# Products with the values in three blocks per group instead of five parts, and score chunks in runs of four, two and four

## The chip, the cores and the metric

One core of a Trainium2 chip runs the whole program. The metric is device time in microseconds: the median of the runs of a kernel, each run one execution. Before the change three runs gave 226.02 us as median, 225.61 the lowest and 228.81 the highest.

## The reference

For x of shape (4, 512, 128), float32, a block of three parts with residuals is computed: `x = x + 0.5*ffn(ln(x))`, `x = x + attention(ln(x))`, `x = x + 0.5*ffn(ln(x))`. The feed-forward has a hidden width of 512, and weights that each batch changes by a product of some of its own rows. The change touches the attention alone:

```
q, k, v = split(ln(x) @ w_attn + b_attn)          # 16 heads of 8 columns
attn = where(causal, (q @ k.T) * scale, -inf)     # 512 x 512 for each head and batch
y = softmax(attn) @ v                             # "products with the values"
out = y @ w_proj + b_proj
```

## The kernel before, in words

**Groups and steps.** The attention works through 16 groups of four heads: group t = 4b + j, with b the batch (0 to 3) and j the quarter of the heads (0 to 3). It is a pipeline of steps, one for each group. In one step TensorE issues, by an order written out by hand (`STEPS`, line 302, from the strings in lines 298 to 301; `attention`, line 1079), work of several groups at once. `LATER` (line 306) says how many steps after its scores a group's part comes.

- S0 to S9 (`scores`, line 980): the ten score chunks of this step's group, line 978, each written to a bank of a ring, and beside each the chunk E0 to E9, line 1002: the transposed scores of the group of two steps before, with its row maxima already subtracted, ready for the exponential. S and E use different halves of the rows of TensorE's array.
- V (`pv`, line 1024, matmuls in line 1036): the products with the values of the group of three steps before. Four heads stand beside each other, 32 columns of the array each. Their sums go to one bank, `y_ps`, which two groups (an even j and the odd one after it) share.
- M (`max_transposes`, line 1015, matmuls in line 1020): the row maxima of the group before, transposed.
- Y (line 1046), in the odd steps alone: the sums of a finished pair, transposed. YT (line 1053) in the step with j = 0 and PROJ (line 1063) in the step with j = 2: the last transposition and the projection of a batch.

**V.** `V_PARTS` (line 304) splits the products in five parts of (key block, first column, last column): block 0 in two halves of 256 columns, block 1 with 384 columns, block 2 with 256, block 3 with 128. Each part is four matmuls, one for each head, and each float32 matmul stands as two records in the profile, so a part is eight records. Part 0 waits until POOL has staged the values, and in odd steps until ScalarE has copied the sums of the pair before out of `y_ps` (`y_evac`, `y_out` in line 784, copy in line 787). Every part waits for POOL's causal mask of its key block (`p_masked`).

**The ring.** S, M, Y, YT and PROJ take the four banks of the ring in turn (`TURNS`, line 313; `ring_before`, line 342): each waits until what stood four turns before has been read. A chunk S has been read when VectorE has taken its row maxima (`maxima`, line 1306, line 1315: one instruction of 512 columns for S0 to S3, 384 and 128 for S4 to S7, twice 256 for S8 and S9, each followed by a read of the accumulator into `nmax`). In an even step S3 stands four turns behind S9 of the step before; in an odd step, where Y lies between S1 and S2, it stands four turns behind S0 of its own step. The order of the turns leaves V out, as V takes no bank.

**The other engines.** ScalarE takes the exponentials (`exps`, line 743, line 749), one of 512 columns for each E, from three banks: E of chunk c waits for the exponential of chunk c - 3. Between them it copies M (line 758), Y (line 797), YT (line 807) and PROJ (line 802). POOL splits the row maxima in three terms once S9's maxima are there (`split_max`, line 588, the last term in line 600), which M waits for; it also stages the values (line 607) and masks (line 619). VectorE takes a reciprocal of the denominators (line 1332) between the maxima of S3 and S4 in odd steps. SyncE loads the rows.

**The ends.** The first V stands in step 3. Before it TensorE issues two filler matmuls (`warm`, line 1069). After step 15 there are no scores left: step 16 issues E of group 14 with V of group 13, then the projection of batch 2 and `transposes(2, 0)`; step 17 issues E of group 15 with V of group 14; then V of group 15 by itself, with `transposes(2, 1)` among it (lines 1153 to 1162), and then the last feed-forward, which begins with `up(1, 0)` (line 1163, matmuls in line 905).

Of the kernel before, what the change touches and what calls it, by code (L numbers as in the profile page):

```python
# [28 lines left out]
P = 128  # L29
# [8 lines left out]
def macaron_program(nc, x, w_attn, b_attn, w_proj, b_proj, W1, b1, W2, b2, scale, out):  # L38
    B, T, C = x.shape
# [3 lines left out]
    NT = T // P  # L43
# [14 lines left out]
    with ExitStack() as ctx:  # L58
# [68 lines left out]
        v_st = sb("v_st", [P, 2, NT, 4, 32])  # L127
        PT = sb("PT", [P, 2, E_CHUNKS * 512])
# [30 lines left out]
        y_ps = PS[:, 7, :]  # L159
# [52 lines left out]
        p_masked = sem("p_masked")  # L212
# [82 lines left out]

        EVEN = "S0 S1 V0 S2 S3 V1 M S4 S5 V2 S6 S7 V3 S8 S9 V4"
        ODD = "S0 S1 V0 Y S2 S3 V1 M S4 S5 V2 S6 S7 V3 S8 S9 V4"
        FIRST = "S0 S1 V0 S2 S3 V1 M S4 S5 YT V2 S6 S7 V3 S8 S9 V4"  # L300
        THIRD = "S0 S1 V0 S2 S3 V1 M S4 S5 PROJ V2 S6 S7 V3 S8 S9 V4"
        STEPS = [order.split() for order in (FIRST, ODD, THIRD, ODD)]

        V_PARTS = ((0, 0, 256), (0, 256, 512), (1, 128, 512), (2, 256, 512), (3, 384, 512))

        LATER = {"S": 0, "V": 3, "M": 1, "Y": 4, "YT": QUADS + 1, "PROJ": QUADS + 3}

# [543 lines left out]
        def _(pe):  # L851
# [9 lines left out]
            for r in range(HB):  # L861
                last = pe.transpose(w1_ps[:, r * P:(r + 1) * P], w1_raw[:, r, :], ident[:, :])
# [17 lines left out]
            def transposes(kind, b):  # L880
                n = ln(kind, b)
                pe.wait_ge(ln_done, n + 1)
                need(pe, xT_ok, n)
                if (kind, b) == (2, 0):

                    pe.wait_ge(s_max, S_CHUNKS * NQ)
                    pe.wait_ge(p_evac, B - 2)
                if (kind, b) == (1, B - 2):

                    pe.wait_ge(gelu_done, HB * (B - 1) + 2)  # L890
                bank = tq_ps[b] if kind == 1 else t_ps[kind // 2]
# [73 lines left out]
            for r in range(HB):  # L965
                last = pe.transpose(w2_ps[:, r * P:(r + 1) * P], w2_raw[:, r * P:(r + 1) * P], ident[:, :])
# [57 lines left out]
            def pv(b, j, n):  # L1024

                t = 4 * b + j
                kblk, lo, hi = V_PARTS[n]
                if n == 0:
                    pe.wait_ge(vst_ok, t + 1)
                    if j % 2 == 0:  # L1030
                        need(pe, y_evac, pair(b, j))
                pe.wait_ge(p_masked, 4 * t + (1, 2, 4, 4)[kblk])
                for hh in range(4):
                    off, w = p_at(hh, kblk)
                    off -= kblk * P
                    last = pe.matmul(y_ps[32 * hh:32 * hh + 32, lo:hi], v_st[:, j % 2, kblk, hh, :],  # L1036
                                     PT[:, j % 2, off + lo:off + hi], start=(n == 0 and j % 2 == 0),
                                     stop=(kblk == NT - 1 and j % 2 == 1))
                if kblk == NT - 1:
                    last.then_inc(pv_done, 1)  # L1040

            def y_transposes(b, j):
# [113 lines left out]
            attention(B, [1])  # L1156
            pv(B - 1, 3, 0)
            pv(B - 1, 3, 1)
            pv(B - 1, 3, 2)
            transposes(2, 1)  # L1160
            pv(B - 1, 3, 3)
            pv(B - 1, 3, 4)
            up(1, 0)
            y_transposes(B - 1, 3)
            up(1, 1)
# [263 lines left out]
```

## Time and profile before

| what | value |
|---|---|
| median of the runs before | 226.02 us (225.61 to 228.81, 3 runs) |
| time of the profiled execution | 225.41 us |
| its span, from the first to the last instruction | 223.7 us |
| TensorE's mean granted clock, as a share of full speed | 0.99 |

A profile is one execution. Its span is shorter than its time by 1.7 us, which lie around the instructions. PE is TensorE's matmuls and PEld its weight loads, DVE is VectorE, ACT is ScalarE, POOL is GpSimd. "idle before" in square brackets is the time in which an engine did nothing ahead of an instruction, with what ended it. Ends of matmuls are modelled, so below the distance from one start to the next is used for TensorE.

### The profile page before, as it was taken

The numbers are of one execution on the slowest core, as the hardware profiler recorded it, in microseconds if no ns is written. First come the engines' busy times: TensorE is split into PE (matmuls) and PEld (weight loads), VectorE is DVE, ScalarE is ACT, GpSimd is POOL, SyncE is SP. The second block draws the span as 40 slices with busy tenths as digits, with TensorE's granted clock in tenths as the row PEclk, the third lists the DMA queues.
The fourth block names the chain that finished last, engine by engine and source line by source line (L and its number), as shares of the span: only waits on it lengthen the run. The fifth ranks groups of instructions, "written<-read, shape, count | busy, mean of one in ns | idle before, by whom it ended". The sixth has DMA issues, their size and how long they took to land.

```text
span 223.7 us, 5944 instructions
## 1 busy us (share of the span) xinstructions
PE 201.9 (90%) x1755; PEld 104.8 (47%) x1755; DVE 187.8 (84%) x770; ACT 146.3 (65%) x264; POOL 110.6 (49%) x217
## 2 busy tenths in 40 slices
PE   4899999999966989999989899899899899999993
PEld 1568757546413233424333344333333345489763
DVE  4599969879978999999999989999989957838511
ACT  2262562540578788879879789789789896931440
POOL 3445301182395686686537547645657768303000
PEclk9999999999999799999999999999999999999999
DMA  5623039645044223362202202210200050023311
GB/s 179 185 79 98 17 111 299 187 139 206 0 146 146 70 75 126 110 197 73 63 14 75 74 7 73 71 56 23 67 1 2 3 176 17 1 98 80 108 50 47
DMA packets 20899, 19.86 MB, mean 89 GB/s; under 512 B 2062, under 2 KB 19852, under 8 KB 20876
## 3 DMA queue, kind: packets, MB, share of 16 engines
q1 hardware_dynamic: 20048, 19.04, 27.2%
q10 hardware_dynamic: 828, 0.53, 0.8%
q8 instruction: 12, 0.20, 0.4%
q14 instruction: 11, 0.09, 0.1%
HBM read 12.00 MB, written 7.37 MB: 87 GB/s over the span
## 4 chain that ended last, share of the span: by engine, by line
PE 56%; DVE 18%; issue 10%; ACT 5%; POOL 4%; DMA 3%; DVEq 1%; ACTq 1%; POOLq 0%
PE PS L927 11%; PE PS L905 11%; PE PS L1036 9%; DVE PS L1315 8%; PE PS L978 7%; DVE nmax L1315 6%; PE PS L1002 4%; PE PS L893 3%; DMA scale_bc<-in_L_ffn_scale 3%; PE PS L1063 2%; PE PS L941 2%; PE PS L1020 2%; PE PS L958 1%; ACT qf L739 1%; PE PS L1053 1%
## 5 line engine op out<-in xcount | busy, mean ns | idle before, releaser
L1315 DVE CUSTOM_DVE_ANT_0 PS<-PS,causal 128x512 f32<-128x512 f32 (+3 forms) x256 | 116.1, 528 | 6.7 <-PE PS L978 6.5
L749 ACT ACTIVATE PT<-PS 128x512 f32<-128x512 f32 x160 | 86.3, 593 | 8.8 <-PE PS L1002 7.3
L619 POOL TENSOR_SCALAR_AFFINE_SELECT PT<-PT 128x512 f32<-128x512 f32 x64 | 39.6, 641 | 32.6 <-ACT PT L749 32.3
L978 PE MATMUL PS<-kb,qb 48*128 48x512 bf16 (+3 forms) x256 | 52.1, 303 | 4.0 <-DVE nmax L1315 2.0
L1036 PE MATMUL PS<-PT,v_st 128*32 128x256 f32 (+2 forms) x640 | 50.7, 393 | 2.9 <-ACT yT_raw L787 2.2
L1002 PE MATMUL PS<-qb,kb 51*128 51x128 bf16 (+3 forms) x256 | 51.4, 303 | 0.3 <-ACT PT L749 0.2
L978 PEld LDWEIGHTS PS<-kb,qb 48*128 48x128 bf16 x256 | 17.7, 94 | 40.2 <-DVE nmax L1315 21.1
L1315 DVE DVE_READ_ACCUMULATOR2_ANT nmax<- 128x1 f32 x256 | 36.4, 142 | 0.0
L927 PEld LDWEIGHTS PS<-w2e,hT 128*128 128x128 f32 x256 | 30.2, 192 | 2.2 <-issue 2.1
L927 PE MATMUL PS<-w2e,hT 128*128 128x128 f32 x256 | 31.2, 276 | 0.0
L532 POOL TENSOR_TENSOR rstd<-var_eps,mhalf 128x4 f32<-128x4 f32 x12 | 12.3, 1026 | 35.0 <-DVE var_eps L1196 31.9
L905 PE MATMUL PS<-xT,w1e 128*128 128x512 f32 x64 | 29.5, 599 | 0.0
L725 ACT ACTIVATE hT<-PS,b_cols 128x512 f32<-128x512 f32 x32 | 21.7, 688 | 11.0 <-PE PS L905 10.3
L1036 PEld LDWEIGHTS PS<-PT,v_st 128*32 128x32 f32 x640 | 13.1, 108 | 21.4 <-issue 15.9
L1002 PEld LDWEIGHTS PS<-qb,kb 51*128 51x128 bf16 x256 | 17.6, 94 | 7.6 <-ACT PT L749 3.0
L1206 DVE TENSOR_SCALAR xn<-x_sb,mv,rstd 128x128 f32<-128x128 f32 x48 | 14.4, 376 | 2.9 <-POOL rstd L532 2.7
L905 PEld LDWEIGHTS PS<-xT,w1e 128*128 128x128 f32 x64 | 11.4, 190 | 11.4 <-issue 10.7
L714 ACT ACTIVATE xT<-PS 128x512 f32<-128x512 f32 x8 | 4.8, 596 | 15.3 <-PE PS L893 15.3
L758 ACT ACTIVATE nmaxT<-PS 12x512 bf16<-12x512 bf16 x16 | 9.3, 583 | 5.4 <-PE PS L1020 5.2
L1257 DVE SCALAR_TENSOR_TENSOR x_sb<-PS,x_sb 128x512 f32<-128x512 f32 x8 | 5.5, 686 | 8.7 <-PE PS L927 8.7
L1189 DVE BATCH_NORM_STATS2 stats<-x_sb 128x6 f32<-128x128 f32 x48 | 10.4, 279 | 1.8 <-DMA x_sb<-in_L_attn_x 1.6
L1243 DVE SCALAR_TENSOR_TENSOR w2e<-even_bc,odd_s,w2T 128x128 f32<-128x128 f32 x28 | 10.5, 442 | 0.0
(106 smaller groups left out, 206.9 us busy)
## 6 DMA issues: line engine op xcount, KB each, us to landing
even_bc<-even_rows SPq DMA_DIRECT2D x7, 512.0 KB, 3.7
qb<-q_rows SPq DMA_DIRECT2D x32, 96.0 KB, 2.3
kb<-k_rows SPq DMA_DIRECT2D x32, 96.0 KB, 2.3
q_rows<-qp SPq DMA_DIRECT2D x4, 384.0 KB, 2.8
k_rows<-kp SPq DMA_DIRECT2D x4, 384.0 KB, 2.6
x_sb<-in_L_attn_x SPq DMA_DIRECT2D x4, 256.0 KB, 5.6
q_rows<-qp SPq DMA_DIRECT2D x4, 256.0 KB, 3.0
k_rows<-kp SPq DMA_DIRECT2D x4, 256.0 KB, 2.9
```

The lines of the kernel that those rows point to most:

```text
L532: pool.tensor_tensor(rstd[:, n % 2, :], var_eps[:, n % 2, :], mhalf[:, :], ALU.pow).then_inc(ln_rstd, 1)
L619: pool.affine_select(out=part, in_=part, compare_op=ALU.is_ge, fill=0.0, base=0, pattern=[[0, 4], [1, P]], channel_multiplier=-1).then_inc ...
L725: act.activation(hT[:, g % 2, i, :], h_bank(g, i), ACT.Gelu, bias=b_cols[:, i:i + 1]).then_inc(gelu_done, 1)
L749: act.activation(PT[:, j % 2, c * 512:(c + 1) * 512], e_bank(j, c), ACT.Exp).then_inc(exp_done, 1)
L905: pe.matmul(h_bank(g, i), w1e[:, g % 2, i * P:(i + 1) * P], xT[:, g % 2, :]).then_inc(h_done, 1)
L927: last = pe.matmul(bank[:, t * P:(t + 1) * P], hT[:, g % 2, i, t * P:(t + 1) * P], w2e[:, g % 2, i * P:(i + 1) * P], start=(f == 1 and i = ...
L978: return pe.matmul(dst, rows_of(qb, hh, j, ROWS)[:, i * P:w], rows_of(kb, hh, j, ROWS)[:, 0:w])
L1002: return pe.matmul(e_bank(j2, c)[:, off:off + w], rows_of(kb, hh, j2, ROWS + 3)[:, kblk * P:(kblk + 1) * P], rows_of(qb, hh, j2, ROWS + 3) ...
L1036: last = pe.matmul(y_ps[32 * hh:32 * hh + 32, lo:hi], v_st[:, j % 2, kblk, hh, :], PT[:, j % 2, off + lo:off + hi], start=(n == 0 and j % ...
L1206: last = dve.tensor_scalar(xn[:, b, i, :], src[:, b * NT + i, :], mv[:, n % 2, i, 0:1], rstd[:, n % 2, i:i + 1], ALU.subtract, ALU.mult)
L1243: last = dve.scalar_tensor_tensor(out=rows(w2e[:, g % 2, :]), in0=e[:, i, :].rearrange("p (q r) -> p r q", r=4), scalar=odd_s[:, g % 2, 4 ...
L1315: return dve.tensor_tensor_reduce(out=src, in0=src, in1=causal[:, T - src.shape[1]:T], scale=-1.0, scalar=-NEG, op0=ALU.add, op1=ALU.min, ...
```

## The change

`V_PARTS` becomes `V_BLOCKS`: key block 0 in one piece of 512 columns (V0), block 1 with 384 (V1), and blocks 2 and 3 together (V2). V0 comes behind S3, V1 where the part of block 1 stood before, and V2 at the end of the step, so that scores come in runs of four, two and four. In odd steps Y now comes ahead of V0. The order of the turns of the ring stays as it was. At the end `transposes(2, 1)` stands between V1 and V2 of the last group, where it stood behind the part of block 1.

```diff
-        EVEN = "S0 S1 V0 S2 S3 V1 M S4 S5 V2 S6 S7 V3 S8 S9 V4"
-        ODD = "S0 S1 V0 Y S2 S3 V1 M S4 S5 V2 S6 S7 V3 S8 S9 V4"
-        FIRST = "S0 S1 V0 S2 S3 V1 M S4 S5 YT V2 S6 S7 V3 S8 S9 V4"
-        THIRD = "S0 S1 V0 S2 S3 V1 M S4 S5 PROJ V2 S6 S7 V3 S8 S9 V4"
+        FIRST = "S0 S1 S2 S3 V0 M S4 S5 YT V1 S6 S7 S8 S9 V2"
+        ODD = "S0 S1 Y S2 S3 V0 M S4 S5 V1 S6 S7 S8 S9 V2"
+        THIRD = "S0 S1 S2 S3 V0 M S4 S5 PROJ V1 S6 S7 S8 S9 V2"
...
-        V_PARTS = ((0, 0, 256), (0, 256, 512), (1, 128, 512), (2, 256, 512), (3, 384, 512))
+        V_BLOCKS = (((0, 0),), ((1, P),), ((2, 2 * P), (3, 3 * P)))
...
-                pe.wait_ge(p_masked, 4 * t + (1, 2, 4, 4)[kblk])
-                for hh in range(4):
...
+                pe.wait_ge(p_masked, 4 * t + (1, 2, 4)[n])
+                for kblk, lo in V_BLOCKS[n]:
+                    for hh in range(4):
+                        off, w = p_at(hh, kblk)
+                        off -= kblk * P
+                        last = pe.matmul(y_ps[32 * hh:32 * hh + 32, lo:T], v_st[:, j % 2, kblk, hh, :],
+                                         PT[:, j % 2, off + lo:off + T], start=(n == 0 and j % 2 == 0),
+                                         stop=(kblk == NT - 1 and j % 2 == 1))
+                if n == 2:
...
             pv(B - 1, 3, 0)
             pv(B - 1, 3, 1)
+            transposes(2, 1)
             pv(B - 1, 3, 2)
-            transposes(2, 1)
-            pv(B - 1, 3, 3)
-            pv(B - 1, 3, 4)
```

## Rows read from the trace of the kernel before

**Rows 1.** The page: busy time of each engine, share of the span, instructions.
```profile
PE 201.9 (90%) x1755; PEld 104.8 (47%) x1755; DVE 187.8 (84%) x770; ACT 146.3 (65%) x264; POOL 110.6 (49%) x217
```

**Rows 2.** Windows: length; busy PE, PEld, DVE, ACT, POOL (instructions); clock; DMA share, GB/s.
```profile
104.00:119.11 15.11, 13.65 (x161) 5.53 (x160) 14.63 (x66) 12.74 (x26) 7.67 (x19) 1.00 0.17 50
...
175.00:188.50 13.50, 13.50 (x159) 6.25 (x157) 9.43 (x37) 11.34 (x22) 9.87 (x15) 1.00 0.23 80
```

**Rows 3.** Timeline of VectorE: start, length; its waits in even steps, YT, PROJ.
```profile
116.09 0.57 DVE L1315 CUSTOM_DVE_ANT_0 PS<-PS,causal 128x384 f32<-128x384 f32 x1 [0.48 <-PE PS L978]
...
131.83 0.57 DVE L1315 CUSTOM_DVE_ANT_0 PS<-PS,causal 128x384 f32<-128x384 f32 x1 [0.98 <-PE PS L978]
```

**Rows 4.** The chain that ended last: V parts of 256, 128 columns, four in a row.
```profile
177.11 0.57 PE PS L1036 x8
...
178.24 0.36 PE PS L1036 x8
...
185.30 1.86 PE PS L1036 x32
```

**Rows 5.** Timeline of TensorE, step 9 (odd): V0, S3, V1, M, S4.
```profile
118.80 0.64 PE L1036 MATMUL PS<-PT,v_st 128*32 128x256 f32 x8 [0.54 <-ACT yT_raw L787]
...
120.19 0.38 PE L978 MATMUL PS<-kb,qb 48*128 48x512 bf16 x1
120.49 0.64 PE L1036 MATMUL PS<-PT,v_st 128*32 128x256 f32 x8
120.95 0.39 PE L1020 MATMUL PS<-ident_b,nmax_p 128*12 128x128 bf16 x4
121.27 0.33 PE L978 MATMUL PS<-kb,qb 48*128 48x384 bf16 x1
```

**Rows 6.** Timeline of TensorE, step 8 (even): S3, M, S6.
```profile
111.55 0.39 PE L978 MATMUL PS<-kb,qb 48*128 48x512 bf16 x1 [0.25 <-DVE nmax L1315]
...
112.98 0.38 PE L1020 MATMUL PS<-ident_b,nmax_p 128*12 128x128 bf16 x4 [0.40 <-POOL nmax_p L600]
...
115.51 0.33 PE L978 MATMUL PS<-kb,qb 48*128 48x384 bf16 x1
```

**Rows 7.** Timeline of VectorE: S0 of step 8; S0, S1, reciprocal, S4 of step 9.
```profile
111.35 0.73 DVE L1315 CUSTOM_DVE_ANT_0 PS<-PS,causal 128x512 f32<-128x512 f32 x1
...
119.11 0.73 DVE L1315 CUSTOM_DVE_ANT_0 PS<-PS,causal 128x512 f32<-128x512 f32 x1
...
119.76 0.73 DVE L1315 CUSTOM_DVE_ANT_0 PS<-PS,causal 128x512 f32<-128x512 f32 x1
...
121.80 0.35 DVE L1332 RECIPROCAL rden<-w_raw 128x32 f32<-128x32 f32 x1
122.06 0.54 DVE L1315 CUSTOM_DVE_ANT_0 PS<-PS,causal 128x384 f32<-128x384 f32 x1
```

**Rows 8.** Timeline of ScalarE, step 16: exponentials 6 to 9.
```profile
177.20 2.06 ACT L749 ACTIVATE PT<-PS 128x512 f32<-128x512 f32 x4
```

**Rows 9.** Timeline of TensorE in the tail: E6 and E7, E8 and E9, PROJ, `up(1, 0)`.
```profile
176.71 0.40 PE L1002 MATMUL PS<-qb,kb 51*128 51x384 bf16 x4
...
177.61 0.63 PE L1002 MATMUL PS<-qb,kb 51*128 51x256 bf16 x4
...
178.52 1.16 PE L1063 MATMUL PS<-wproj,yT 128*128 128x128 f32 x8
...
188.47 3.70 PE L905 MATMUL PS<-xT,w1e 128*128 128x512 f32 x8
```

**Rows 10.** Windows in step 3, columns as in rows 2.
```profile
74.50:75.00 0.50, 0.50 (x10) 0.15 (x8) 0.50 (x5) 0.50 (x2) 0.29 (x1) 0.50 0.68 191
...
76.00:76.50 0.50, 0.50 (x12) 0.20 (x9) 0.50 (x3) 0.36 (x1) 0.42 (x2) 1.00 0.00 0
```

**Rows 11.** Timeline of TensorE, step 3: V0, S2.
```profile
74.45 1.08 PE L1036 MATMUL PS<-PT,v_st 128*32 128x256 f32 x8
75.47 0.60 PE L978 MATMUL PS<-kb,qb 48*128 48x512 bf16 x1
```

More of the change, by code:

```diff
@@ L1026, in pv @@
                 t = 4 * b + j
-                kblk, lo, hi = V_PARTS[n]
                 if n == 0:
@@ L1031, in pv @@
                         need(pe, y_evac, pair(b, j))
-                pe.wait_ge(p_masked, 4 * t + (1, 2, 4, 4)[kblk])
-                for hh in range(4):
[L1034 to L1039, printed above, removed]
+                pe.wait_ge(p_masked, 4 * t + (1, 2, 4)[n])
[7 more added lines that the diff above has]
+                if n == 2:
                     last.then_inc(pv_done, 1)
```

## The prediction

> **What bounds the kernel now.** I read the page's engine table first, then windows over pairs of steps, then VectorE's waits, then the timelines of one odd and one even step, and last the tail. The page puts PE at 90% and DVE at 84% of the span [rows 1], which does not say which of them bounds the attention. The windows do: in the two steps from 104.00 to 119.11 VectorE is busy 14.63 of 15.11 us and TensorE 13.65 [rows 2]. VectorE's only waits there are for S6, 0.48 us in an even step with YT and 0.98 us in one with PROJ [rows 3], each twice, 2.9 us in all. So from step 3 to step 15 VectorE's row maxima set the pace, and work taken from TensorE is worth nothing unless it takes away one of those waits. After the last maxima it is the other way round: from 175.00 to 188.50 TensorE is busy 13.50 of 13.50 us [rows 2], and what is late there is late at the end.
>
> **The change: TensorE's work.** In the chain a part of 256 columns takes 0.57 us, one of 128 takes 0.36, and four parts in a row with 128 + 256 + 256 + 384 = 1024 columns take 1.86 [rows 4]. That is 0.21 us for each 128 columns and 0.15 for each part that stands alone (8 x 0.21 + 0.15 = 1.83, near 1.86). Before, a group pays 10 x 0.21 + 5 x 0.15 = 2.85 us; after, with the same 1280 columns in three pieces, 10 x 0.21 + 3 x 0.15 = 2.55. So 0.30 us of TensorE's time goes in each group, 4.8 us in all 16, and with it 8 matmul records and 8 weight loads of a group (PEld is busy 47% [rows 1], beside the matmuls). No row shows 512 columns in one matmul of this kind: from below 4 x 0.21 + 0.15 = 0.99, from above two parts of 256, 1.14. The row shows a lower price for a part just ahead of M, 0.46 from the start of V1 to that of M [rows 5], so V0 in its new place holds M up by 0.46 + 0.42 = 0.88 at least and 0.57 + 0.46 = 1.03 at most; I take the middle.
>
> **Odd steps.** V0 in odd steps waited for ScalarE's copy until 118.80 [rows 5]; that wait now stands at Y, behind which S2 and all later parts queue, but Y starts at the same 118.80 and S2 has no use of earlier time, as the next limit is S3. S3 may be issued when S0's maxima are taken. A wait of this kind ends 0.20 us after VectorE goes on to the next maxima: in step 8 S3 starts at 111.55 and VectorE began S0 at 111.35 [rows 6, 7]. In step 9 that gives 119.76 + 0.20 = 119.96. Before, V0 had stood ahead of it, S3 came at 120.19, and only a part of 256 columns lay between S3 and M. Now the whole of V0 lies there, and TensorE has nothing to fill its wait ahead of S3. Counting on: V0 at 119.96 + 0.30 (120.49 - 120.19) = 120.26, M 0.88 to 1.03 later, S4 another 0.32 later (121.27 - 120.95), so S4 at 121.46 to 121.61, where it was 121.27. VectorE gets a chunk of this kind 0.58 us after it is issued (S6: 115.51 to 116.09 [rows 3, 6]), so at 122.04 to 122.19, that is 2.93 to 3.08 after it began S0. It took S4 at 122.06, 2.95 after [rows 7]. Cost: -0.02 to +0.13, I take 0.05, in four steps of this shape (9, 11, 13, 15): 0.2 us. In steps 5 and 7 VectorE is free earlier, after 4 x 0.65 + 0.26 = 2.86 (0.65 from S0 to S1, 0.26 from the reciprocal to S4 [rows 7]): 0.14 each, 0.3. Step 3 has no reciprocal, so VectorE is free after 2.60, and 0.33 to 0.48 is lost: 0.4. Sum for the odd steps: 0.9 us. The reciprocal is thus the cover of this edit; where it is missing the wait shows. Bounds: 7 x -0.02 = -0.1 below, and 4 x 0.13 + 2 x 0.22 + 0.48 = 1.4 above.
>
> **Even steps.** S3 starts 0.20 after VectorE begins S0, V0 0.30 later, and M could go 0.50 + 0.88 to 1.03 = 1.38 to 1.53 after S0. M waits for POOL's split of the maxima until 112.98 - 111.35 = 1.63 after it [rows 6, 7]. V0 is hidden in that wait, with 0.1 us to spare. From M on the order is S4, S5, YT or PROJ, key block 1, S6, as before: the waits of 0.48 and 0.98 stay. Behind S6 the part of block 2 no longer stands between S7 and S8; VectorE is then two chunks behind TensorE, so this is no gain and no loss. V2's end also decides when ScalarE may copy the sums, but ScalarE's own exponentials 6 to 9 end as late. Sum 0.
>
> **The tail.** With no scores left, TensorE runs in E and V alone, and here the part of block 2 had given ScalarE time. In step 16 E6 starts at 176.71 and E8 at 177.61 [rows 9], 0.90 apart: 0.33 for E6 and E7 and 0.57 for the part. Without it E8 starts at 177.04, but E9 must wait for exponential 6, one of four in 2.06 us from 177.20 on [rows 8]: 177.72 at the earliest. E8 and E9 took 178.52 - 0.36 - 177.61 = 0.55 together [rows 4, 9], so E9 ends at 178.00, and V2 with 3 x 0.21 + 0.15 = 0.78 at 178.78. PROJ started at 178.52 [rows 9], so it is 0.26 or a little more late, with what the merging saves already in it; I take 0.3. Step 17 has the same wait before E9; I take 0.3 again. Sum 0.6, and it reaches `up(1, 0)` at 188.47 [rows 9], since TensorE has no slack before it [rows 2]. Bounds: -0.6 if neither wait comes and 0.30 is saved twice; +0.9 if step 17 also waits at E3, which Y and V0 no longer part from E0. The last group's V had its parts in a row already, and `transposes(2, 1)` moves past nothing new: 0.
>
> **Sum.** 0.9 + 0 + 0.6 = 1.5 us more. Against the profiled execution's 225.41 us (span 223.7) that is 226.9; that execution was 0.6 below the median of the runs, 226.02, so the median is forecast at 227.5.
>
> **Rivals.**
> First, on the other side: TensorE's saving is passed on. If 0.30 us in each step lets S6 come early enough, VectorE's 2.9 us of waits go, and the tail saves 0.6: 226.0 - 3.5 = 222.5 us, faster. It decides at S6 of the even steps, which would have to start 0.5 to 1.0 us earlier against VectorE's S0. For it: TensorE is busy 90% there, close to a bound, and each part that stands alone pays 0.15 [rows 4]. Against it: S6 follows from M, and M from POOL. The Trainium skill speaks for this rival: its page TensorEngine Tiling (Array Packing), section Tiling Modes, says that a change of tiling mode drains TensorE, and V in columns among scores in rows changes it at each part. By that rule the four fewer changes in a step are a gain wherever TensorE bounds.
>
> Second: the clock. TensorE was granted 0.50 in step 3 and 1.00 from 76.00 on [rows 10]; these are 1.2 and 2.4 GHz. V0 had kept it at work for 1.02 us from 74.45 to 75.47 [rows 11], and now it waits there for VectorE. If the clock rises later, V0 at half clock takes 2 x (1.02 - 0.15) + 0.15 = 1.89 in place of 1.0, M and S4 some 0.4 more: 1.3 us on top, 228.8. For it: the new gap. Against it: the scores on both sides of the gap are still work. The Trainium skill's page TensorE: Matmul & The Clock Gate, Part 1, says that the throttled state is the default and activity releases it, which would be this rival's cause.
>
> Third: nothing shows. Odd steps at their lower bound and waits in the tail that come out as large as what is saved: 226.0, give or take 0.8. For it: all terms above are below 0.5 us. Against it: seven steps have to come out at one end.
>
> Fourth: the merging saves nothing, V0 costs 1.14 and V2 0.93. Then odd steps cost their upper 1.4 and the tail 0.9, 228.3; this is the upper end of the forecast's own range, 226.8 to 228.6.
>
> **Chances.** Forecast with the fourth 0.44, first 0.18, second 0.14, third 0.19, something else 0.05. A difference of 2%, 4.5 us, is about what a measurement of this kernel tells from no change. Faster by that needs 221.5, beyond the first rival's sum: 0.04. Slower by that needs 230.5, the second and fourth together: 0.06. Within: 0.90. The range leaves out part of the first rival and the end of the second: 223.8 to 229.4.
>
> **What would show it.** Right: V0 near 0.99 us; in odd steps S4 issued some 0.3 us later against VectorE's S0, VectorE's S4 at 2.95 to 3.05 after S0, and a wait ahead of S4 in step 3; waits of 0.48 and 0.98 at S6 unchanged; E9 waiting for ScalarE in steps 16 and 17. Wrong: waits at S6 gone or shorter, PROJ of the tail earlier against the last maxima than before, or the clock rising at another place.

## The result and the profile after

Four runs of the changed kernel have a median of 229.69 us (228.73 to 230.29), four of the kernel before 226.56 us (225.61 to 228.81). The ratio is 1.0132, with a 95% interval of 1.0085 to 1.0178: slower by 3.1 us, where 1.5 us were forecast. The median of before stood at 226.02 when the forecast was made; a fourth run moved it to 226.56. Ratios here and below leave out slow runs, those more than 1.5% above the fastest of the same kernel, while medians and ranges are of all runs. The profiled execution of the changed kernel took 229.09 us, its span is 227.4 us against 223.7, and TensorE's mean granted clock is 0.984 against 0.990.

In the profiles of the changed kernel and of most experiments the line numbers differ by up to three from those of before: 977 and 978 are S, 1001 and 1002 E, 1035 and 1036 V, 1019 and 1020 M, 1312 and 1313 the maxima.

The page's engine table of the kernel after answers to [rows 1]:

```profile
PE 200.8 (88%) x1627; PEld 104.4 (46%) x1627; DVE 187.4 (82%) x770; ACT 145.6 (64%) x264; POOL 110.0 (48%) x217
```

128 matmul records went, 8 in each of 16 groups, as forecast, and TensorE's busy time fell by 1.1 us. Nothing of that says where the time went. The starts of S0's maxima on VectorE do, as VectorE paces the steps. From each to the next, in us, read off VectorE's timelines of the two kernels:

| step | before | after | difference |
|---|---|---|---|
| up to S0 of step 3 | 74.84 | 75.04 | +0.20 |
| 3 | 7.18 | 9.07 | +1.89 |
| 4 | 7.37 | 7.60 | +0.23 |
| 5 and 7 | 7.39, 7.39 | 7.50, 7.51 | +0.11, +0.12 |
| 6, 8, 10, 12, 14 | 7.18, 7.76, 8.27, 7.77, 8.26 | 7.17, 7.76, 8.27, 7.76, 8.26 | -0.02 together |
| 9, 11, 13 | 7.48, 7.46, 7.47 | 7.58, 7.50, 7.58 | +0.10, +0.04, +0.11 |
| 15, up to M of step 16 | 8.87 | 8.90 | +0.03 |
| tail, M of step 16 to `up(1, 0)` | 13.78 | 14.64 | +0.86 |

The sum is 3.67 of the span's 3.7 us. The first 0.20 are there before any changed instruction has run: VectorE's first wait for the rows of x is 1.87 us after and 1.64 us before. Half of all the loss stands in one step, step 3. VectorE's S0 of steps 3 and 4, before and then after:

```profile
74.84 0.73 DVE L1315 CUSTOM_DVE_ANT_0 PS<-PS,causal 128x512 f32<-128x512 f32 x1
...
82.02 0.73 DVE L1315 CUSTOM_DVE_ANT_0 PS<-PS,causal 128x512 f32<-128x512 f32 x1
```

```profile
75.04 0.74 DVE L1312 CUSTOM_DVE_ANT_0 PS<-PS,causal 128x512 f32<-128x512 f32 x1
...
84.11 0.74 DVE L1312 CUSTOM_DVE_ANT_0 PS<-PS,causal 128x512 f32<-128x512 f32 x1
```

**Step 3.** Windows of step 3 of the kernel after, columns as in [rows 2], beside [rows 10]:

```profile
74.00:76.00 2.00, 1.04 (x6) 0.21 (x4) 2.00 (x10) 1.10 (x3) 1.53 (x5) 0.50 0.65 185
76.00:78.00 2.00, 2.00 (x10) 0.33 (x9) 1.78 (x6) 1.12 (x2) 1.30 (x5) 0.50 0.00 0
78.00:80.00 2.00, 2.00 (x20) 0.94 (x19) 0.65 (x3) 1.19 (x3) 0.99 (x1) 0.50 0.00 0
80.00:82.00 2.00, 1.83 (x24) 0.62 (x16) 1.90 (x11) 1.34 (x3) 0.00 (x0) 0.96 0.02 6
```

The granted clock stays at 0.50, the lower of its two levels (1.2 of 2.4 GHz), until 80 us. Before it was at 1.00 from 76.00 on [rows 10]. In the third window VectorE is busy 0.65 of 2.00 us: for once the pacing engine stands still. TensorE's timeline of the same stretch, beside [rows 11]: S1, S2, S3, V0, M, S4.

```profile
73.72 0.60 PE L977 MATMUL PS<-kb,qb 48*128 48x512 bf16 x1
...
75.25 0.60 PE L977 MATMUL PS<-kb,qb 48*128 48x512 bf16 x1 [0.92 <-DVE nmax L1312]
...
75.90 0.60 PE L977 MATMUL PS<-kb,qb 48*128 48x512 bf16 x1
...
76.43 1.93 PE L1035 MATMUL PS<-PT,v_st 128*32 128x512 f32 x8
78.14 0.63 PE L1019 MATMUL PS<-ident_b,nmax_p 128*12 128x128 bf16 x4
78.71 0.50 PE L977 MATMUL PS<-kb,qb 48*128 48x384 bf16 x1
```

Where V0 stood before, TensorE now has an idle 0.92 us ahead of S2. Then all of V0 lies between S3 and M and takes 78.14 - 76.43 = 1.71 us at the lower clock, where step 9 has 0.89 (below), and M another 0.57, where step 9 has 0.32. S4 comes that much later, and VectorE's timeline shows who waits. Its waits in step 3 and in steps 8 and 10:

```profile
79.35 0.57 DVE L1312 CUSTOM_DVE_ANT_0 PS<-PS,causal 128x384 f32<-128x384 f32 x1 [1.56 <-PE PS L977]
...
118.63 0.57 DVE L1312 CUSTOM_DVE_ANT_0 PS<-PS,causal 128x384 f32<-128x384 f32 x1 [0.48 <-PE PS L977]
...
134.48 0.57 DVE L1312 CUSTOM_DVE_ANT_0 PS<-PS,causal 128x384 f32<-128x384 f32 x1 [0.98 <-PE PS L977]
```

The first is S4 of step 3, 1.56 us that the kernel before does not have. The other two are S6 in an even step with YT and in one with PROJ: 0.48 and 0.98 us, to the hundredth those of [rows 3]. Step 4 inherits part of the delay: POOL reaches `split_max` late, after a conversion of 1.16 us that began at 84.06, and VectorE waits 0.32 us once more, at 87.17.

**An odd step, 9.** TensorE: Y, S3, V0, M, S4, beside [rows 5].

```profile
121.20 0.65 PE L1045 MATMUL PS<-ident,yT_raw 128*128 128x128 f32 x4 [0.32 <-ACT yT_raw L786]
...
122.51 0.39 PE L977 MATMUL PS<-kb,qb 48*128 48x512 bf16 x1 [0.26 <-DVE nmax L1312]
...
122.90 1.06 PE L1035 MATMUL PS<-PT,v_st 128*32 128x512 f32 x8
123.79 0.39 PE L1019 MATMUL PS<-ident_b,nmax_p 128*12 128x128 bf16 x4
124.11 0.33 PE L977 MATMUL PS<-kb,qb 48*128 48x384 bf16 x1
```

And VectorE in the same step: S0, the reciprocal, S4, beside [rows 7].

```profile
121.65 0.74 DVE L1312 CUSTOM_DVE_ANT_0 PS<-PS,causal 128x512 f32<-128x512 f32 x1
...
124.24 0.36 DVE L1329 RECIPROCAL rden<-w_raw 128x32 f32<-128x32 f32 x1
124.68 0.57 DVE L1312 CUSTOM_DVE_ANT_0 PS<-PS,causal 128x384 f32<-128x384 f32 x1
```

S4 is issued 124.11 - 121.65 = 2.46 us after VectorE began S0, where it was 2.16, and VectorE takes it 3.03 us after S0, where it was 2.95. From the start of V0 to that of M lie 0.89 us.

**The tail.** TensorE in steps 16 and 17: M; E6 to E8; E9; PROJ; E9 of step 17; `up(1, 0)`. Beside [rows 9].

```profile
177.50 0.39 PE L1019 MATMUL PS<-ident_b,nmax_p 128*12 128x128 bf16 x4 [0.46 <-POOL nmax_p L599]
...
179.52 0.61 PE L1001 MATMUL PS<-qb,kb 51*128 51x384 bf16 x6
180.66 0.39 PE L1001 MATMUL PS<-qb,kb 51*128 51x256 bf16 x2 [0.53 <-ACT PT L748]
...
181.77 1.16 PE L1062 MATMUL PS<-wproj,yT 128*128 128x128 f32 x8
...
188.16 0.39 PE L1001 MATMUL PS<-qb,kb 51*128 51x256 bf16 x2 [0.23 <-ACT PT L748]
...
192.14 1.13 PE L904 MATMUL PS<-xT,w1e 128*128 128x512 f32 x2
```

M of step 16 before, from which [rows 9] go on:

```profile
174.69 0.39 PE L1020 MATMUL PS<-ident_b,nmax_p 128*12 128x128 bf16 x4 [0.83 <-POOL nmax_p L600]
```

E9 waits for ScalarE in both steps, 0.53 and 0.23 us. M to PROJ takes 4.27 us, where it took 3.83; PROJ to `up(1, 0)` 10.37, where it took 9.95. So the two steps lose 0.44 and 0.42 us. ScalarE's exponentials 6 to 9 of step 16, beside [rows 8], still run without a break:

```profile
180.01 2.06 ACT L748 ACTIVATE PT<-PS 128x512 f32<-128x512 f32 x4
```

The first of the four ends near 180.01 + 2.06/4 = 180.53, and E9 starts 0.13 us behind it.

### The profile page after: what moved, and what is told of

Same layout as the page of the kernel before. It is cut to its first block, busy times and chain, and to the rows that moved or that the text cites. A ratio compares the mean times of both kernels' runs of the same rounds, so it can differ in the third digit from the quotient of the medians.

```text
span 227.4 us, 5690 instructions
## 1 busy us (share of the span) xinstructions
PE 200.8 (88%) x1627; PEld 104.4 (46%) x1627; DVE 187.4 (82%) x770; ACT 145.6 (64%) x264; POOL 110.0 (48%) x217
## 3 DMA queue, kind: packets, MB, share of 16 engines
HBM read 12.00 MB, written 7.37 MB: 85 GB/s over the span
## 4 chain that ended last, share of the span: by engine, by line
PE 59%; DVE 18%; issue 9%; ACT 7%; DMA 3%; POOL 2%; DVEq 1%; ACTq 1%; POOLq 0%
PE PS L1035 12%; PE PS L926 11%; PE PS L904 11%; PE PS L977 8%; DVE PS L1312 8%; DVE nmax L1312 6%; PE PS L1001 4%; DMA scale_bc<-in_L_ffn_scale 3%; PE PS L892 3%; ACT PT L748 2%; PE PS L1062 2%; PE PS L940 2%; PE PS L1019 2%; PE PS L957 1%; ACT qf L738 1%
## 5 line engine op out<-in xcount | busy, mean ns | idle before, releaser
L748 ACT ACTIVATE PT<-PS 128x512 f32<-128x512 f32 x160 | 85.4, 598 | 8.7 <-PE PS L1001 7.6
L977 PE MATMUL PS<-kb,qb 48*128 48x512 bf16 (+3 forms) x256 | 53.1, 306 | 10.1 <-DVE nmax L1312 7.5
L1001 PE MATMUL PS<-qb,kb 51*128 51x128 bf16 (+3 forms) x256 | 52.3, 306 | 2.1 <-ACT PT L748 2.0
L1035 PE MATMUL PS<-PT,v_st 128*32 128x128 f32 (+3 forms) x512 | 45.1, 450 | 0.0
L977 PEld LDWEIGHTS PS<-kb,qb 48*128 48x128 bf16 x256 | 18.4, 94 | 43.5 <-DVE nmax L1312 24.0
L1312 DVE DVE_READ_ACCUMULATOR2_ANT nmax<- 128x1 f32 x256 | 37.4, 146 | 0.0
L1035 PEld LDWEIGHTS PS<-PT,v_st 128*32 128x32 f32 x512 | 12.0, 109 | 13.3 <-issue 8.8
```

The costliest lines, as they stand in the source:

```text
L748: act.activation(PT[:, j % 2, c * 512:(c + 1) * 512], e_bank(j, c), ACT.Exp).then_inc(exp_done, 1)
L977: return pe.matmul(dst, rows_of(qb, hh, j, ROWS)[:, i * P:w], rows_of(kb, hh, j, ROWS)[:, 0:w])
L1001: return pe.matmul(e_bank(j2, c)[:, off:off + w], rows_of(kb, hh, j2, ROWS + 3)[:, kblk * P:(kblk + 1) * P], rows_of(qb, hh, j2, ROWS + 3) ...
L1035: last = pe.matmul(y_ps[32 * hh:32 * hh + 32, lo:T], v_st[:, j % 2, kblk, hh, :], PT[:, j % 2, off + lo:off + T], start=(n == 0 and j % 2 ...
L1312: return dve.tensor_tensor_reduce(out=src, in0=src, in1=causal[:, T - src.shape[1]:T], scale=-1.0, scalar=-NEG, op0=ALU.add, op1=ALU.min, ...
```

## The experiments

The experiments come in four sets, each with runs of the kernel before on the same chip (medians 226.36, 227.07, 227.24 and 227.21 us; the last set is x12_mixed alone). Ratios are to that kernel, with 95% intervals; the changed kernel has 1.0132. Diffs are against the changed kernel and leave out what only makes room for the new order. The first four ask for each term by itself: the clock, the place of V0 in step 3, the tail, the width of the pieces.

**x1_fill: work in the gap of step 3.** Two filler matmuls, whose result nothing reads, go between S1 and S2 of step 3.

```diff
-            attention(0, [3])
+            attention(0, [3], {(3, "S1"): lambda: warm(7, True)})
```

> The changed kernel with two filler matmuls between S1 and S2 of step 3, where TensorE now has nothing to do; nothing else differs. Clock theory: the gap there keeps the granted clock at 0.50 until 80; filled, it rises near 76 as before the change, step 3 (VectorE's S0 of step 3 to its S0 of step 4) takes 7.5 to 7.7 us instead of 9.07, and the time falls by 1.4 to 1.5, to about 228.2. Rival: V0's length and place alone make M late in step 3, whatever the clock does: step 3 stays near 9 us and the time at 229.7.

Measured: 228.91 us, 1.0095 [1.0062, 1.0129]. Windows of step 3, columns as in [rows 2]:

```profile
74.00:76.00 2.00, 2.00 (x8) 0.24 (x4) 2.00 (x11) 1.08 (x2) 1.58 (x4) 0.50 0.64 196
76.00:78.00 2.00, 1.98 (x12) 0.44 (x11) 1.93 (x6) 1.20 (x2) 1.25 (x5) 0.50 0.00 0
78.00:80.00 2.00, 2.00 (x20) 0.92 (x19) 0.50 (x3) 1.04 (x2) 1.15 (x2) 0.50 0.00 0
```

The gap is filled, TensorE is shown busy in 5.98 of 6.00 us, and the clock stays at 0.50 all the same; step 3 takes 8.99 us. So the idle 0.92 us ahead of S2 cannot be all that keeps the clock down, as the second rival had it. One profile does not settle it, though: six of the twelve runs had a mean clock of 0.992 or more, and none of the four of the changed kernel had.

**x2_step3: V0 back behind S1, in step 3 alone.** Whole and 512 wide, at the place where the first half stood before.

```diff
+        SPECIAL = {(0, 3): "S0 S1 V0 Y S2 S3 M S4 S5 V1 S6 S7 S8 S9 V2".split()}
...
-                    for what in STEPS[j]:
+                    for what in (SPECIAL.get((b, j)) if isinstance(b, int) else None) or STEPS[j]:
```

> The changed kernel with V0, 512 columns wide, between S1 and S2 in step 3 alone. Clock theory: step 3 takes 7.2 us as before the change and the time falls by 1.9, to about 227.8. Rival (the clock's rise falls where it falls, by chance): step 3 stays near 9 us. Between the two: the clock rises early but V0 in one piece costs something even here, 7.3 to 7.6.

Measured: 226.97 us, 1.0019 [0.9988, 1.0051]: one step's order gives back most of the loss. Windows:

```profile
74.00:76.00 2.00, 2.00 (x12) 0.22 (x12) 2.00 (x9) 0.79 (x2) 1.49 (x5) 0.50 0.55 165
76.00:78.00 2.00, 2.00 (x24) 0.73 (x24) 1.72 (x7) 1.34 (x3) 0.63 (x3) 0.79 0.00 0
```

The clock rises within the second window; step 3 takes 7.57 us and step 4 7.18. Eleven of the twelve runs had a mean clock of 0.989 or more. The tail is the changed kernel's, 14.63 us.

**x3_tail: steps 16 and 17 in pairs.** V0 behind S1 and V2 between S7 and S8 in these two steps alone, so that there is something ahead of E9 again.

```diff
+        SPECIAL = {(4, 0): "S0 S1 V0 S2 S3 M S4 S5 YT V1 S6 S7 V2 S8 S9".split(), (4, 1): "S0 S1 V0 Y S2 S3 M S4 S5 V1 S6 S7 V2 S8 S9".split()}
```

> The changed kernel with steps 16 and 17 alone in pairs again: V0 behind E1, V2 between E7 and E8. Theory (runs of four E leave TensorE waiting for ScalarE): the waits ahead of E9 go, and from M of step 16 to up(1, 0) it takes 13.5 to 13.8 us instead of 14.64, as TensorE also keeps 0.15 us for each part merged; the time falls by 0.9 to 1.1, to about 228.7. Rival: the tail is bound by ScalarE's exponentials and copies in any order, and the wait goes to another place: 14.4 or more, no change in time.

Measured: 229.10 us, 1.0102 [1.0071, 1.0134]. TensorE in the tail: M, E8 and E9, `up(1, 0)`.

```profile
178.60 0.39 PE L1020 MATMUL PS<-ident_b,nmax_p 128*12 128x128 bf16 x4 [0.91 <-POOL nmax_p L600]
...
181.73 0.41 PE L1002 MATMUL PS<-qb,kb 51*128 51x256 bf16 x4
...
192.30 1.98 PE L905 MATMUL PS<-xT,w1e 128*128 128x512 f32 x4
```

E8 and E9 stand in a row without a wait, and M to `up(1, 0)` takes 13.70 us, 0.94 less than in the changed kernel. The tail's loss is the place of the blocks, V2's above all, as the wait that went stood behind it; V0 moved too, and was not tried by itself. The whole time shows little of it, since this profile's step 3 took 9.73 us, with the clock at 0.50 from 75 until 82 us, and no run had a mean clock above 0.985.

**x4_five: the new places, the old widths.** Five parts, of which V0 and V1 (key block 0) and V3 and V4 (blocks 2 and 3) stand in a row.

```diff
-        ODD = "S0 S1 Y S2 S3 V0 M S4 S5 V1 S6 S7 S8 S9 V2"
+        ODD = "S0 S1 Y S2 S3 V0 V1 M S4 S5 V2 S6 S7 S8 S9 V3 V4"
...
-        V_BLOCKS = (((0, 0),), ((1, P),), ((2, 2 * P), (3, 3 * P)))
+        V_PARTS = ((0, 0, 256), (0, 256, 512), (1, 128, 512), (2, 256, 512), (3, 384, 512))
...
```

> Five parts as before the change, but at the places of the three blocks, V0 and V1 in a row behind S3, V3 and V4 in a row behind S9. Theory (the place does it, not the width, as parts in a row pay the 0.15 us once): the same as the changed kernel within 0.5 us, 229.2 to 230.2, and V0 with V1 take 0.99 to 1.03 us together. Rival (each matmul has its own price): 0.15 us more in each odd step and in the tail, 230.5 to 231.5.

Measured: 228.91 us, 1.0109 [1.0055, 1.0163]. TensorE in step 9, the two halves of block 0 and M:

```profile
122.73 1.07 PE L1036 MATMUL PS<-PT,v_st 128*32 128x256 f32 x16
123.62 0.39 PE L1020 MATMUL PS<-ident_b,nmax_p 128*12 128x128 bf16 x4
```

Two halves in a row need 0.89 us up to M, as much as one piece of 512 columns. The tail is 14.64 us in both. So wider matmuls show no gain of their own; what the change does, its places do. In step 3 TensorE waits 1.14 us ahead of S2, the clock is at 0.50 from 75.6 to 79.1 us, and the step takes 8.61 us.

The next four ask what keeps the clock down, and whether another order keeps the new widths without the loss.

**x5_early: fillers in step 2.** Five filler matmuls ahead of step 2, three behind its S7, where TensorE has slack; the order of step 3 stays.

```diff
-                for n in range(2):
+                for n in range(count):
...
+            warm(7, False, 5)
...
+                               (2, "S7"): lambda: warm(7, True, 3),
```

> The changed kernel with filler matmuls in step 2, five ahead of TensorE's wait for the last q and three behind S7, so that it is at work in the gaps ahead of the place where the granted clock falls. Clock theory: if the clock then stays at 1.00 through step 3, that step takes 7.5 to 7.7 us (0.4 more than before the change, for V0's place) instead of 8.6 to 9.7, and the time is 1.4 us below the changed kernel's, a ratio near 1.007 to the kernel before. Rival: V0's place alone costs the 1.9 us, and step 3 stays near 9 us with the clock at 1.00. If the clock falls all the same, the run tells nothing of it.

Measured: 228.47 us, 1.0066 [1.0028, 1.0103]. Windows of step 3:

```profile
74.00:76.00 2.00, 0.61 (x4) 0.19 (x4) 2.00 (x9) 1.16 (x3) 1.55 (x5) 1.00 0.62 184
76.00:78.00 2.00, 2.00 (x26) 0.87 (x28) 1.94 (x7) 1.38 (x4) 1.54 (x4) 1.00 0.00 0
```

In this profile the clock is 1.00 until the last matmuls, as the means say of five of the twelve runs (0.998 or more); the others lie between 0.984 and 0.992. Step 3 takes 7.34 us and step 4 7.41, in place of 9.07 and 7.60; the other steps and the tail (14.64) are as in the changed kernel. The same order with V0 between S3 and M costs 0.16 us at the full clock, and 1.89 where the clock is at half until 80 us. All that is left of the loss in this profile, 7.34 - 7.18 in step 3, 0.04 in step 4, 0.5 in the odd steps and 0.86 in the tail, is 1.6 us. The fastest runs of the set say the same, 226.78 us against 225.17.

**x6_odd: V0 behind S1 in all odd steps.** What x2_step3 does in one step.

```diff
-        ODD = "S0 S1 Y S2 S3 V0 M S4 S5 V1 S6 S7 S8 S9 V2"
+        ODD = "S0 S1 V0 Y S2 S3 M S4 S5 V1 S6 S7 S8 S9 V2"
```

> The changed kernel with V0, 512 columns wide, behind S1 and ahead of Y in all odd steps; even steps and the tail's runs of four stay. Theory (V0's place in odd steps costs 0.1 us each and 1.5 to 1.9 in step 3): steps 5, 7, 9, 11, 13 take 7.37 to 7.48 us as before the change instead of 7.50 to 7.60, step 3 about 7.6, and the time falls by about 2.0 us, a ratio near 1.005. Rival (the odd steps' 0.1 us come from the runs of four around them or from V0's width): they stay at 7.50 to 7.60.

Measured: 230.14 us, 1.0144 [1.0104, 1.0185]: no better. In the profile steps 3 and 4 take 7.18 us each, at the full clock, but the clock is at 0.50 from 188 to 191.5 us, under the last group's V, and the tail takes 16.74 us in place of 14.64. This hides what step 3 gave back, and whether the order moved the lower clock there or chance did, the run does not tell. What the order itself does stands in the steps 9, 11 and 13: they take 7.76 us, more than with V0 behind S3. TensorE in step 9: V0, Y, S2.

```profile
119.32 1.07 PE L1035 MATMUL PS<-PT,v_st 128*32 128x512 f32 x8 [0.32 <-ACT yT_raw L786]
120.31 0.66 PE L1045 MATMUL PS<-ident,yT_raw 128*128 128x128 f32 x4
120.90 0.39 PE L977 MATMUL PS<-kb,qb 48*128 48x512 bf16 x1
```

VectorE's answer to it, the maxima of S2:

```profile
121.48 0.70 DVE L1312 CUSTOM_DVE_ANT_0 PS<-PS,causal 128x512 f32<-128x512 f32 x1 [0.27 <-PE PS L977]
```

V0 waits for ScalarE's copy, then 0.99 us of V0 and 0.59 of Y lie ahead of S2, and VectorE runs dry there. The expectation had left this wait out.

**x7_pairs and x8_even: three blocks among pairs of scores.** In both V0 stands behind S1; x7_pairs has V2 between S7 and S8 in all steps, x8_even in the odd steps alone, with V1 behind S7 and V2 behind S9 in the even ones.

```diff
-        FIRST = "S0 S1 S2 S3 V0 M S4 S5 YT V1 S6 S7 S8 S9 V2"
+        FIRST = "S0 S1 V0 S2 S3 M S4 S5 YT V1 S6 S7 V2 S8 S9"
-        ODD = "S0 S1 Y S2 S3 V0 M S4 S5 V1 S6 S7 S8 S9 V2"
+        ODD = "S0 S1 V0 Y S2 S3 M S4 S5 V1 S6 S7 V2 S8 S9"
-        THIRD = "S0 S1 S2 S3 V0 M S4 S5 PROJ V1 S6 S7 S8 S9 V2"
+        THIRD = "S0 S1 V0 S2 S3 M S4 S5 PROJ V1 S6 S7 V2 S8 S9"
```

That is x7_pairs. x8_even has the same odd steps, and in the even ones:

```diff
+        FIRST = "S0 S1 V0 S2 S3 M S4 S5 YT S6 S7 V1 S8 S9 V2"
...
+        THIRD = "S0 S1 V0 S2 S3 M S4 S5 PROJ S6 S7 V1 S8 S9 V2"
```

> Three blocks, but all scores in pairs: V0 behind S1, V1 where it was, V2 between S7 and S8, everywhere. Theory: the odd steps as in the run before, and the tail from M of step 16 to up(1, 0) near 13.7 us; the change's whole loss is gone but for 0.4 us in step 3, a ratio of 1.000 to 1.003. The merged blocks' 0.30 us of TensorE in each step bring nothing, as VectorE paces; VectorE's waits ahead of S6 stay at 0.48 and 0.98. Rival (TensorE's saving is passed on): those waits shrink, a ratio of 0.985 to 0.995.

> As the kernel with all scores in pairs, but in even steps V1 stands behind S7 and V2 behind S9, so that nothing but YT or PROJ lies between S5 and S6. Theory (the wait ahead of S6 is V1's 0.78 us in the line between M and S6): the wait with YT goes from 0.48 to 0, that with PROJ from 0.98 to 0.2, 2.5 us less in all, and the time lands 2 us below the kernel before, a ratio of 0.988 to 0.993. Rival (S6 follows POOL and the ring, not V1): the waits stay and so does the time, a ratio of 1.000 to 1.003; or the wait moves to S8.

Measured: x7_pairs 231.06 us, 1.0179 [1.0127, 1.0230]; x8_even 228.94 us, 1.0064 [1.0020, 1.0107]. VectorE's maxima of S2 in an odd step of x7_pairs:

```profile
124.49 0.70 DVE L1312 CUSTOM_DVE_ANT_0 PS<-PS,causal 128x512 f32<-128x512 f32 x1 [0.62 <-PE PS L977]
```

VectorE's maxima of S6 in a PROJ step of x8_even, and of S2 in the odd step after it:

```profile
134.32 0.57 DVE L1312 CUSTOM_DVE_ANT_0 PS<-PS,causal 128x384 f32<-128x384 f32 x1 [0.20 <-PE PS L977]
...
139.43 0.70 DVE L1312 CUSTOM_DVE_ANT_0 PS<-PS,causal 128x512 f32<-128x512 f32 x1 [0.64 <-PE PS L977]
```

With V1 behind S7 the even steps lose their waits at S6: 7.18 us in place of 7.76 with YT, 7.49 in place of 8.27 with PROJ. But in both kernels the odd steps wait 0.35 to 0.64 us at S2, where x6_odd waits 0.27, and they take 7.85 to 8.14 us. As in x6_odd, all of V0 and Y lie ahead of S2 and wait for ScalarE's copy. V2 ahead of E8 and E9 may delay that copy further in x7_pairs; in the even steps of x8_even V2 stands behind S9, so there it is not V2. The times hold one thing more: both profiles have the clock at 0.50 at 9 to 14 us, long before the first V (x7_pairs at 67 to 71 too), and S0 of step 3 comes at 77.29 and 76.91 us in place of 75.04. At a mean clock of 1.000 two runs of x8_even took 226.65 and 226.69 us. For x7_pairs neither theory's number came out, but its tail, 13.69 us, did; the gain of x8_even's even steps came as expected, its time did not.

The third set, and x12_mixed behind it, put together what had held.

**x9_halves: block 0 in halves again, in odd steps alone.** V3 and V4 are its halves, at the places where they stood before; all else is the changed kernel.

```diff
-        ODD = "S0 S1 Y S2 S3 V0 M S4 S5 V1 S6 S7 S8 S9 V2"
+        ODD = "S0 S1 V3 Y S2 S3 V4 M S4 S5 V1 S6 S7 S8 S9 V2"
...
+        V_BLOCKS = (((0, 0, T),), ((1, P, T),), ((2, 2 * P, T), (3, 3 * P, T)), ((0, 0, 256),), ((0, 256, T),))
```

> The changed kernel with key block 0 in two halves of 256 columns in odd steps alone, at their old places behind S1 and behind S3; even steps and the tail's order as changed. Theory (the change's loss in odd steps is that all of V0 lies between S3 and M, or ahead of S2, where halves fill both gaps): step 3 about 7.2 us where the clock is up by 76, steps 5 and 7 at 7.40, 9, 11 and 13 at 7.40 to 7.48; 2.0 to 2.4 us below the changed kernel, a ratio of 1.002 to 1.005, the rest being the tail's 0.9. Rival (the runs of four S6 to S9 delay the odd steps): 7.50 to 7.60 stays.

Measured: 227.20 us, 1.0020 [0.9983, 1.0057]. The odd steps take 7.18 (step 3, with the lower clock at 65 to 69 us instead) and 7.38 to 7.39 us, a little less than before, the even steps are as they were, and the tail is 14.63. What the new place of V0 costs in odd steps is gone with it.

**x10_best and x11_bestfill.** The halves of x9_halves, the tail in pairs as in x3_tail but with these halves, and in even steps V1 and V2 behind S9, with PROJ behind S7; x11_bestfill adds the fillers of x5_early.

```diff
-        THIRD = "S0 S1 S2 S3 V0 M S4 S5 PROJ V1 S6 S7 S8 S9 V2"
+        THIRD = "S0 S1 S2 S3 V0 M S4 S5 S6 S7 PROJ S8 S9 V1 V2"
```

> Halves in odd steps as in the run before it; even steps S6 to S9 in a run ahead of V1 and V2, with PROJ behind S7; the tail's two steps in pairs. Theory: VectorE's waits of 0.48 and 0.98 us ahead of S6 go (2.9 us) and come back nowhere, as ScalarE's exponentials end earlier and with them the copy that V and Y of the next step wait for; even steps 7.18 to 7.3, the tail from M of step 16 to up(1, 0) near 13.7; a ratio of 0.984 to 0.990. Rival (the wait moves on, as it did to S2 when V1 went behind S7): S2 of the odd steps is late by 0.3 to 0.6 and the ratio is 0.995 to 1.002.

> The run before with the filler matmuls in step 2 as well. Theory: with halves in step 3 the low clock costs that step little, so the clock held up is worth 0 to 0.4 us; the same ratio within 0.3%. Rival (the low clock costs in steps 1 to 4 wherever it falls): 0.5 to 1 us less.

Measured: x10_best 229.13 us, 1.0122 [1.0066, 1.0178]; x11_bestfill 229.52 us, 1.0143 [1.0086, 1.0200], with step 3 at 7.18 us. VectorE in an odd step of x10_best, S0 and S2:

```profile
137.85 0.70 DVE L1313 CUSTOM_DVE_ANT_0 PS<-PS,causal 128x512 f32<-128x512 f32 x1 [0.98 <-PE PS L978]
...
139.87 0.70 DVE L1313 CUSTOM_DVE_ANT_0 PS<-PS,causal 128x512 f32<-128x512 f32 x1 [0.61 <-PE PS L978]
```

The waits of the even steps at S6 are gone and stand in the odd steps: for the 0.48 us with YT there are 0.41 at S2, and for the 0.98 with PROJ these 0.98 at S0 and 0.61 at S2, as V1 and V2 in a row now lie ahead of them, behind PROJ. That is what x10_best's rival describes, but the ratio lies above its 0.995 to 1.002. Part of the rest is the clock: it was at 0.50 from 103 to 107 us in both profiles, and steps 6 and 7 took 8.37 and 8.38 us in x10_best and 8.59 and 8.16 in x11_bestfill. Between the two kernels the ratio differs by 0.2%, as x11_bestfill's theory had it.

**x12_mixed: V1 behind S7 in even steps, halves in odd steps, the tail in pairs.**

```diff
-        FIRST = "S0 S1 S2 S3 V0 M S4 S5 YT V1 S6 S7 S8 S9 V2"
-        ODD = "S0 S1 Y S2 S3 V0 M S4 S5 V1 S6 S7 S8 S9 V2"
-        THIRD = "S0 S1 S2 S3 V0 M S4 S5 PROJ V1 S6 S7 S8 S9 V2"
+        FIRST = "S0 S1 S2 S3 V0 M S4 S5 YT S6 S7 V1 S8 S9 V2"
+        ODD = "S0 S1 V3 Y S2 S3 V4 M S4 S5 V1 S6 S7 S8 S9 V2"
+        THIRD = "S0 S1 S2 S3 V0 M S4 S5 PROJ S6 S7 V1 S8 S9 V2"
+        SPECIAL = {(4, 0): "S0 S1 V3 S2 S3 V4 M S4 S5 YT V1 S6 S7 V2 S8 S9".split(), (4, 1): "S0 S1 V3 Y S2 S3 V4 M S4 S5 V1 S6 S7 V2 S8 S9".split()}
```

> Halves of key block 0 in odd steps; in even steps V0 whole behind S3, V1 behind S7 and V2 behind S9; the tail's two steps in pairs. Theory: in even steps nothing but YT or PROJ lies between S5 and S6, so VectorE's waits there go to 0 and 0.2 (2.5 us less), and as V1 still ends ahead of E9's exponential, the copy of the sums comes as early against VectorE as before; only behind PROJ S2 of the next step is late by 0.3 to 0.4. The tail near 13.7. Sum 1.5 to 2.0 us below the kernel before, a ratio of 0.991 to 0.995. Rival (what even steps save comes back as a wait at S2 of the odd step, as in the two runs that moved V1 and V2): 0.997 to 1.004.

Measured: 224.79 us (223.38 to 225.26), 0.9893 [0.9846, 0.9940]: faster than both kernels. VectorE's maxima of S6 in step 10 and of S2 in step 11:

```profile
132.53 0.57 DVE L1313 CUSTOM_DVE_ANT_0 PS<-PS,causal 128x384 f32<-128x384 f32 x1 [0.20 <-PE PS L978]
...
137.21 0.70 DVE L1313 CUSTOM_DVE_ANT_0 PS<-PS,causal 128x512 f32<-128x512 f32 x1 [0.21 <-PE PS L978]
```

Steps 8 to 14 take 7.18, 7.55, 7.49, 7.70, 7.18, 7.56 and 7.48 us, 2.3 us less in all than before, and the tail 13.45, 0.3 less; from S0 of step 15 to M of step 16 it takes 9.10, 0.2 more.

This profile has the low clock in step 3 too, which hides part of the gain and shows something else. Windows of step 3:

```profile
76.00:78.00 2.00, 2.00 (x16) 0.82 (x16) 1.78 (x6) 1.18 (x3) 1.29 (x5) 0.50 0.00 0
78.00:80.00 2.00, 2.00 (x16) 0.46 (x12) 1.51 (x8) 1.61 (x3) 0.99 (x1) 0.50 0.01 3
```

Up to S7 step 3 has here the order and the pieces of the kernel before, with a half of block 0 ahead of S2 and no gap there. The clock is at 0.50 from 73.4 to 80 us all the same, as in the changed kernel, and the step takes 8.62 us, 1.44 more than before. So a lower clock until 80 us in place of 76 costs 1.44 us with the old places as well, and all of V0 behind S3 adds 0.45 to it (9.07).

**The clock over many runs.** Each run has its mean granted clock, which helps to tell the order's price from the clock's. Of the runs that the ratios use, the lowest time at a mean of 0.998 or more, and the range of those at 0.982 to 0.985, in us:

| kernel | at 0.998 or more | at 0.982 to 0.985 |
|---|---|---|
| before, first set | 225.11 | 227.05 to 227.29 |
| after | none | 228.73 to 230.29 (all four) |
| x1_fill | 226.99 | 228.71 to 229.55 |
| x2_step3 | 226.41 | 229.02 (one run) |
| x5_early | 226.78 | none |
| x9_halves | 225.55 | 227.44 to 227.84 |
| x12_mixed | 223.38 | 224.98 to 225.09 |

At the full clock the changed order, as x1_fill and x5_early have it, costs 226.8 to 227.0 against 225.1: 1.7 to 1.9 us. The rest of the 3.1 us goes with the clock: all four runs of the changed kernel are at 0.982 to 0.984, while of the 29 runs of before in the first set 17 are at 0.989 or more. The order of step 3 has a part in that. x2_step3 and x3_tail differ from the changed kernel in step 3 alone and in the tail alone; of their twelve runs each, in the same set, 11 and 0 are at 0.989 or more.

## Why the prediction was right or wrong

**The step that failed is step 3 in the part on the odd steps.** It was priced like the other odd steps, at the full clock, as 0.4 us for want of a reciprocal. It lost 1.89 us, and 0.23 more in step 4. The price at the full clock was not too low: x5_early shows 0.16. What failed was to leave the clock out of the sum, in a rival with a chance of 0.14, when [rows 10] had the lower level in just this step and [rows 11] had V0 as the long piece of work beside it. Beside step 3 of x12_mixed, 1.44 of the 1.89 us are the lower clock until 80 us and 0.45 the place of V0 under it. The second rival's size was near: it counted on V0 at 1.89 and 1.3 us on top, and V0's start to M's took 1.71. The range, up to 229.4, took in that rival's 228.8, but not together with a tail near its bound, the start's 0.20 and the 0.54 by which the median of before had moved. Two bounds were added up wrongly, without a part in the miss: for the odd steps the lower one is 4 x -0.02 + 2 x 0.07 + 0.33 = 0.4 by its own terms and not -0.1, and the forecast's own range ends at 228.6 in one place and 228.3 in another.

**Why the clock stays low so long is open.** The rival blamed the gap that V0 leaves ahead of S2. Three profiles speak against the gap as the whole cause: x1_fill filled it and stayed at 0.50 until 80 us, x12_mixed never had it and did the same, and x4_five has it and came back 3.5 us after the clock fell. Over the runs the place of V0 matters even so: a mean clock of 0.989 or more is in 11 of 12 runs of x2_step3, in 6 of 12 of x1_fill and in 1 of 22 of the kernels with step 3 as in the change or its places (after, x3_tail, x4_five). A mean does not tell where the lower clock stood. The Trainium skill, page TensorE: Matmul & The Clock Gate, Part 1, says that the throttled state is the default and that activity releases it; the profile of x5_early agrees, with 1.00 in step 3 behind its added work, while x1_fill shows TensorE busy 5.98 of 6.00 us at 0.50. What decides it in a single execution was not found.

**Merging** was right in size: 128 records gone, and V0 holds M up by 0.89 us (forecast 0.88 to 1.03; it lies at the lower end). In step 9 the distances from each piece of V to the next instruction add up to 2.73 us before and 2.47 after, so 0.26 of the 0.30 went. TensorE's busy time, modelled and with more of the lower clock in it, fell by only 1.1 of the 4.8 us that the sum had for all groups. x4_five adds that the 0.15 us for each part are saved by standing in a row, without any wider piece.

**The other odd steps** came out at 0.10, 0.04, 0.11 and 0.03 us (forecast 0.05 each) and 0.11 and 0.12 (forecast 0.14): 0.51 in sum for 0.48. That the sum is so close is partly luck, as the single steps miss by up to 0.06 either way. S4 was issued 0.30 us later and taken 3.03 us after S0, as described. x9_halves confirms the cause: with the halves back, the loss in these steps is gone.

**The even steps** came out at 0, with waits of 0.48 and 0.98 unchanged. The first rival, that TensorE's saving is passed on there, fell as the prediction argued: S6 follows M, and M follows POOL. The Trainium skill, page TensorEngine Tiling (Array Packing), section Tiling Modes, says that a change of tiling mode drains TensorE; the 0.15 us for each lone part agree with that, but no even step became shorter for the fewer changes. What the waits want is that less stands ahead of S6: x8_even and x12_mixed moved V1 behind S7, and the step with YT fell to 7.18 us.

**The tail** was the right mechanism with too small a number: 0.44 and 0.42 us for 0.3 and 0.3, within the bound of 0.9. In step 16 the sum had let E9 start the moment that exponential 6 ends; it started 0.13 us later. x3_tail confirms the places as the cause: with both blocks back among the pairs, the tail takes 0.94 us less.

**Nothing shows** and **the merging saves nothing** both fell: the first by the interval of the ratio, the second by V0's 0.89.

## What to carry to other kernels

In a kernel that another engine paces, a saving on TensorE pays only where it shortens what stands ahead of a wait: here fewer, wider pieces cost 3.1 us with what the clock added, and one piece moved behind the chunks that VectorE waited for, with the small pieces kept where they fill TensorE's own waits and the tail in pairs, gained 2.4. A long piece among short ones is best put where TensorE would wait anyway, and not between a released bank and the next one that the pacing engine wants. Where a profile shows the lower clock in a stretch that the change touches, price that stretch at both levels, and give the lower one a term in the sum. Before two kernels that differ by 1% are compared, the mean clocks of their runs belong beside the times.

## What the runs showed of the hardware

The stretch at the lower clock moves between nearly equal programs, and between runs of one. It ran from 72 to 76 us in the profile of before, from 73 to 80 in that of after, from 65 to 69 in that of x9_halves, which then did step 3 at the full clock in 7.18 us, and from 65 to 69 and again from 75 to 82 in that of x3_tail. It also stood at 9 to 14 us in x7_pairs and x8_even, at 103 to 107 in x10_best and x11_bestfill, and at 188 to 191.5 in x6_odd. A long wait of TensorE is not needed for it: in x6_odd the longest in the 11 us before the clock fell at 188 is 0.53 us. Nor does work always end it: in x12_mixed it went on to 80 with TensorE shown busy in all of the last 4.00 us. Runs of the kernel before in the first set took 227.1 to 227.3 us at mean clocks of 0.983 to 0.985, and 225.1 and 225.3 at 1.000. So the same order of step 3 took 7.34, 9.07 and 9.73 us in three profiles, and a difference of 2 us between two single executions of this kernel may be the clock alone.
